# Bias and response rows seeded into PSUM by ScalarE, and rstd computed for pairs of steps

## What was changed

The response rows and the GLU bias rows (now loaded into all 128 partitions) are copied into the PSUM banks by ScalarE, one copy each per step, and TensorE accumulates onto them; the two response matmuls of the inverse and the two bias matmuls of the GLU are gone, and so are the operations that split the response into two parts. Four matmuls ahead of the first step put the banks into accumulation. GpSimd's layer rstd is computed for two steps at a time, on 128x8 values: its first seven operations in odd steps, for the steps k+3 and k+4, and its last four in even steps, for k+2 and k+3. VectorE takes the statistics of step k+4 between its products and its accumulate. The loop body holds four steps, not two. Ahead of the first step, rstd of steps 0 and 1 is computed together.

```diff
@@ -371,18 +371,24 @@
         def k_par(k):
             return par["u"]
 
+        def k_slot(k, more):
+            return (par["q"] + more) % 4
+
+        def pair_of(k, more):
+            return (k + more) // 2 if isinstance(k, int) else 2 * par["i"] + (par["q"] + more) // 2
+
         def run_steps(eng, step):
 
+            def at(k, q, i=None):
+                par.update(u=q % 2, q=q, i=i)
+                step(k)
             for k in range(4):
-                par["u"] = k % 2
-                step(k)
-            with eng.Fori(2, NL * B // 2 - 2) as i:
-                for u in range(2):
-                    par["u"] = u
-                    step(2 * i + u)
+                at(k, k)
+            with eng.Fori(1, NL * B // 4 - 1) as i:
+                for q in range(4):
+                    at(4 * i + q, q, i)
             for k in range(NL * B - 4, NL * B + 2):
-                par["u"] = k % 2
-                step(k)
+                at(k, k % 4)
 
...
@@ -519,30 +526,45 @@
...
+            def variance(done, w, even, odd, even2, odd2, r, const):
                 pool.tensor_tensor(r[2], even, odd, ALU.add).then_inc(done, 1)
                 pool.tensor_tensor(r[3], even, odd, ALU.subtract).then_inc(done, 1)
...
+                pool.tensor_tensor(r[3], r[7], const[2], ALU.add).then_inc(done, 1)
+
+            def root(done, w, r, const):
                 pool.wait_ge(done, w + 7)
-                pool.tensor_tensor(r[4], r[3], pconst[:, 0, :], ALU.pow).then_inc(done, 1)
...
+                pool.tensor_tensor(r[1], r[5], const[4], ALU.mult).then_inc(done, 1)
+
+            def pair_rows(side):
+                return [lrs[:, side, m, :, :] for m in range(8)], [pconst[:, m, :, :] for m in range(7)]
+
+            def layer_variance(p, slot, side):
+                pool.wait_ge(lstats, 2 * C * (p + 1))
+                s = lstat[:, slot:slot + 2, :, :]
+                variance(lrstd, RSTD * p, s[:, :, :, 1], s[:, :, :, 4], s[:, :, :, 2], s[:, :, :, 5], *pair_rows(side))
+
+            def layer_root(p, side):
+                root(lrstd, RSTD * p, *pair_rows(side))
...
@@ -572,12 +594,14 @@
                     pool.wait_ge(far_step, 2 * k + 1)
                     one = tmps[1][:, :, H:3 * H]
                     pool.tensor_tensor(one, one, tmps[2], ALU.add).then_inc(far_step, 1)
-                if ahead(k, 2):
+                if u == 1 and ahead(k, 3):
                     pool.wait_ge(zn_ready, C * (k + 1))
-                    rstd(lstats, lrstd, k + 2, u)
-                elif k + 2 - NL * B < 2:
-
-                    pool.wait_ge(zn_ready, C * (k + 1))
+                    layer_variance(pair_of(k, 3), k_slot(k, 3), pair_of(par["q"], 3) % 2)
+                elif u == 0 and ahead(k, 2):
+                    layer_root(pair_of(k, 2), pair_of(par["q"], 2) % 2)
+                elif not ahead(k, 2) and k + 2 - NL * B < 2:
+
+                    pool.wait_ge(zn_ready, C * NL * B)
                     rstd(nstats, nrstd, k + 2 - NL * B, u)
...
-            for n in range(2):
-                rstd(lstats, lrstd, n, n)
+            layer_variance(0, 0, 0)
+            layer_root(0, 0)
+            layer_variance(1, 2, 1)
             run_steps(pool, step)
...
@@ -703,30 +728,31 @@
                     act.wait_ge(resp_psum, l + 1)
-                    act.activation(resp_high[:, l, :], ybank[1][:, :], ACT.Identity,
+                    act.activation(resp[:, l, :], ybank[1][:, :], ACT.Identity,
                                    scale=cols[:, l:l + 1]).then_inc(resp_ready, 1)
 
...
+            def make_zn(n, u, pair, side):
+                act.wait_ge(lrstd, RSTD * (pair + 1))
...
-                normalize(zn[:, u, :, :], hb, u, (zn_ready, zn_ready))
...
+                nc.scalar.copy(ybank[u][:, :], of(n, resp)).then_inc(y_seeded, 1)
+
+            def seed_glu(n):
+                rows = b_rows[:, n // B:n // B + 1, :] if isinstance(n, int) else b_rows[:, ds(n // B), :]
+                nc.scalar.copy(glbank[:, :, :].rearrange("p a (c o) -> p (a c) o", c=2),
+                               rows.broadcast_to([P, C, 2 * H])).then_inc(glu_seeded, 1)
+            act.wait_ge(armed, 1)
+            act.wait_ge(small_w, 4)
+            act.wait_ge(resp_ready, NL)
+            seed_y(0, 0)
+            seed_y(1, 1)
+
             def step(k):
                 u = k_par(k)
+                if behind(k, 2):
+                    if at_least(k, 3):
+                        act.wait_ge(glu_ready, k - 2)
+                    seed_glu(k - 2)
                 if ahead(k, 1):
-                    make_zn(k + 1, 1 - u)
+                    make_zn(k + 1, 1 - u, pair_of(k, 1), pair_of(par["q"], 1) % 2)
                 elif k + 1 - NL * B < 2:
                     norm1(k + 1 - NL * B, 1 - u)
                 if behind(k, 1):
@@ -768,6 +812,9 @@
                     if not (isinstance(n, int) and n < 2):
                         act.wait_ge(glu_psum, n - 1)
                     act.activation(y[:, 1 - u, :], ybank[1 - u][:, :], ACT.Gelu_apprx_tanh).then_inc(y_ready, 1)
+                    if behind(k, -1):
+                        act.wait_ge(y_ready, n + 1)
+                        seed_y(k + 1, 1 - u)
                 if behind(k, 2):
                     n = k - 2
...
@@ -958,8 +1005,11 @@
                     pe.matmul(rank[:, c * E:], ones16[:, :], oh16[:, 0:(C - c) * E], start=False, stop=False)
                 pe.matmul(rank, ones16[:, :], cum16[:, :].unsqueeze(1).broadcast_to([P, C, E]),
                           start=False, stop=True).then_inc(rank_psum, 1)
-            pe.wait_ge(ident_ready, 1)
-            pe.wait_ge(resp_split, NL)
+            pe.wait_ge(resp_ready, NL)
+            pe.wait_ge(q8T_ready, B)
+            for bank in (ybank[0][:, :], ybank[1][:, :], glbank[:, 0, :], glbank[:, 1, :]):
+                mm = pe.matmul(bank, ones3[:, :], b_ffn[:, :].unsqueeze(1).broadcast_to([3, C, H]), start=True, stop=True)
+            mm.then_inc(armed, 1)
 
             def step(k):
                 u = k_par(k)
@@ -975,14 +1025,12 @@
                     pe.wait_ge(conv_step, CONV * (n + 1))
-                    if behind(n, 2):
-                        pe.wait_ge(y_ready, n - 1)
-                    pe.matmul(ybank[1 - u][:, :], ident_r[:, :], of(n, resp_high), start=True, stop=False)
-                    pe.matmul(ybank[1 - u][:, :], ident_r[:, :], of(n, resp_low), start=False, stop=False)
+                    pe.wait_ge(y_seeded, n + 1)
                     for c in range(C):
                         for m in range(NK):
                             mm = pe.matmul(ybank[1 - u][:, c * P:(c + 1) * P], acc[:, 1 - u, m, c * H:(c + 1) * H],
-                                           inv[:, m, :], start=False, stop=(c == C - 1 and m == NK - 1))
+                                           inv[:, m, :], start=False, stop=(c == C - 1 and m == NK - 1),
+                                           skip_group_check=True)
                     mm.then_inc(y_psum, 1)
                 if behind(k, 2):
 
@@ -990,18 +1038,13 @@
                     if isinstance(k, int) and k == NL * B + 1:
                         logits(0, 0)
                     pe.wait_ge(y_ready, n + 1)
-                    if not (isinstance(n, int) and n < 1):
-                        pe.wait_ge(glu_ready, n)
-                    dyn = not isinstance(n, int)
-                    wg = w_glu[:, ds(n // B), :].squeeze(1) if dyn else w_glu[:, n // B, :]
-                    bg = b_glu[:, ds(n // B), :].broadcast_to([3, 2, 2 * H]) if dyn \
-                        else b_glu[:, n // B:n // B + 1, :].broadcast_to([3, 2, 2 * H])
+                    pe.wait_ge(glu_seeded, n + 1)
+                    wg = w_glu[:, n // B, :] if isinstance(n, int) else w_glu[:, ds(n // B), :].squeeze(1)
                     for a in range(2):
-                        pe.matmul(glbank[:, a, :], ones3[:, :], bg, start=True, stop=False)
                         for c in range(2):
                             mm = pe.matmul(glbank[:, a, c * 2 * H:(c + 1) * 2 * H],
                                            y[:, u, (2 * a + c) * P:(2 * a + c + 1) * P], wg,
-                                           start=False, stop=(c == 1))
+                                           start=False, stop=(c == 1), skip_group_check=True)
                     mm.then_inc(glu_psum, 1)
                 if isinstance(k, int) and k == NL * B + 1:
...
@@ -1235,10 +1278,9 @@
                 dve.tensor_tensor(v_im[:, u, :, :], vt[:, 2, :, :], vt[:, 3, :, :], ALU.add).then_inc(v_ready, 1)
 
             dve.wait_ge(rows_in, 48)
-            dve.wait_ge(wts_in, 7 * 16)
-            bg = biases_raw[:, 0:NL * 2 * H].rearrange("p (l o) -> p l o", l=NL)
-            ts(bg[:, :, 0:H], bg[:, :, 0:H], 0.5, None, ALU.mult)
-            ts(biases_raw[:, NL * 2 * H:], biases_raw[:, NL * 2 * H:], 0.5, None, ALU.mult)
+            dve.wait_ge(wts_in, 8 * 16)
```

(104 more changed lines are left out.)

16 lines of the change are left out of this document (9 added, 7 removed).

## The computation

```python
for i in range(NL):                       # NL = 4
    z = _layernorm_channels(h, ln_w[i], ln_b[i])
    K = 2.0 * einsum('hn,hnl->hl', C, exp(dtA[:, :, None] * l)).real
    y = irfft(rfft(z, n=2 * L) * rfft(K, n=2 * L))[..., :L]
    y = gelu(y + z * D_skip[:, None])
    out = einsum('oh,bhl->bol', W, y) + bvec[None, :, None]
    h = out[:, :H] * sigmoid(out[:, H:]) + h
```

## The kernel as it stood

| | |
|---|---|
| median of 3 runs | 716.45 us (714.84 to 717.48) |
| profiled execution | 714.75 us, span 712.8 us |
| busy, share of the span | PE 75%, PEld 54%, DVE 73%, ACT 37%, POOL 68% |
| chain that ended last | POOL 28%, PE 22%, DVE 21%, issue 18%, ACT 3%, DMA 3% |
| window 240 to 330 us | PE 90.00, PEld 63.05, DVE 75.67, ACT 29.98, POOL 83.92 us busy, granted clock 1.00 |

### Profiler output for the unedited kernel

One profiled execution on the slowest core, in us unless ns is written; L12 is line 12 of the kernel. 1 busy time (PEld: TensorE's weight loads), 2 busy tenths in 40 slices (PEclk: granted clock), 3 DMA queues, 4 the chain that ended last, 5 costly groups with the idle time before them and its releaser, 6 DMA issues.

```text
span 712.8 us, 11578 instructions
## 1 busy us (share of the span) xinstructions
PE 533.5 (75%) x3001; PEld 381.8 (54%) x3002; DVE 523.3 (73%) x1030; ACT 266.1 (37%) x590; POOL 486.9 (68%) x816
## 2 busy tenths in 40 slices
PE   0046569867999999999999988777666664799910
PEld 0045555544666677766666666444333433788910
DVE  6955577877888888888888865688888988354545
ACT  4977836653233333333333332322233311333321
POOL 2034472565999999999999998478877753165545
PEclk9998779978999999999999999987887898799965
DMA  8000003001000000000000000000000001687862
GB/s 285 5 1 1 1 5 118 1 0 60 0 1 0 0 0 0 0 0 0 0 0 0 1 0 2 0 16 15 15 16 15 15 15 42 170 248 225 245 171 101
DMA packets 23036, 31.89 MB, mean 45 GB/s; under 512 B 3412, under 2 KB 14292, under 8 KB 22488
## 3 DMA queue, kind: packets, MB, share of 16 engines
q1 hardware_dynamic: 14072, 15.46, 6.7%
q10 hardware_dynamic: 6624, 11.28, 5.6%
q0 software_dynamic: 2304, 4.74, 1.9%
HBM read 24.03 MB, written 7.43 MB: 44 GB/s over the span
## 4 chain that ended last, share of the span: by engine, by line
POOL 28%; PE 22%; DVE 21%; issue 18%; ACT 3%; DMA 3%; POOLq 1%; DVEq 1%; ACTq 1%; SPq 1%
PE glbank L1092 5%; POOL rs L529 4%; DVE arena L1420 3%; POOL x_sorted L613 3%; POOL rs L540 3%; POOL arena L518 3%; POOL arena L574 3%; POOL arena L570 2%; PE zbank L972 2%; PE zbank L875 2%; PE zbank L877 2%; ACT arena L711 2%; PE xbank L1082 1%; PE zbank L1082 1%; PE glbank L1002 1%
## 5 line engine op out<-in xcount | busy, mean ns | idle before, releaser
L1420 DVE TENSOR_TENSOR arena<-zbank,spectra 128x384 f32<-128x384 f32 (+3 forms) x128 | 139.1, 1148 | 13.8 <-PE zbank L972 12.7
L711 ACT ACTIVATE arena<-arena,rs 128x128 f32 (+1 forms) x160 | 66.0, 483 | 167.2 <-POOL rs L545 167.2
L972 PE MATMUL zbank<-arena,const 128*128 128x512 f32 x192 | 90.3, 607 | 5.9 <-DVE arena L1420 5.9
L984 PEld LDWEIGHTS ybank<-const,arena 128*128 128x128 f32 x768 | 92.3, 195 | 2.7
L984 PE MATMUL ybank<-const,arena 128*128 128x128 f32 x768 | 92.5, 278 | 0.0
L1002 PE MATMUL glbank<-w_glu,arena 128*128 (+1 forms) x256 | 73.3, 409 | 0.0
L875 PE MATMUL zbank<-arena 128*32 128x64 f32 x128 | 22.1, 276 | 63.9 <-POOL arena L518 63.9
L1427 DVE TENSOR_TENSOR arena<-arena 128x1152 f32<-128x1152 f32 x32 | 43.5, 1360 | 35.8 <-POOL arena L574 35.8
L518 POOL COPY arena<-arena 32x256 f32<-32x256 f32 x32 | 26.8, 839 | 61.1 <-DVE arena L1235 59.4
L634 POOL DMA_INDIRECT y_routed<-arena,ids x40 | 38.3, 959 | 41.9 <-ACT arena L852 41.6
L574 POOL TENSOR_TENSOR arena<-arena 128x768 f32<-128x768 f32 x32 | 57.9, 1808 | 3.5 <-DVE arena L1420 0.9
(11 more groups left out here) (222 smaller groups left out, 1248.0 us busy)
## 6 DMA issues: line engine op xcount, KB each, us to landing
routed<-in_w_routed ACTq DMA_DIRECT2D x42, 256.0 KB
arena<-x_sorted SPq DMA_DIRECT2D x40, 64.5 KB
routed<-in_x SPq DMA_DIRECT2D x1, 2048.0 KB, 10.5
arena<-in_x SPq DMA_DIRECT2D x1, 2048.0 KB, 8.0
arena<-y_routed SPq DMA_DIRECT2D x8, 256.0 KB, 5.2
out<-arena SPq DMA_DIRECT2D x8, 256.0 KB, 2.0
const<-in_const SPq DMA_DIRECT2D x1, 1088.0 KB, 5.0
routed<-in_w_routed SPq DMA_DIRECT2D x1, 1024.0 KB, 4.8
```

What stands on the lines that cost most here:

```text
L711: act.activation(out[:, c, :], src[:, c, :], ACT.Identity, scale=rs[:, u, 0, c:c + 1], bias=rs[:, u, 1, c:c + 1]).then_inc(done[c == C - 1 ...
L972: mm = pe.matmul(zbank[:, m, :], fwd[m], zn[:, u, :, :], start=True, stop=True)
L984: mm = pe.matmul(ybank[1 - u][:, c * P:(c + 1) * P], acc[:, 1 - u, m, c * H:(c + 1) * H], inv[:, m, :], start=False, stop=(c == C - 1 and ...
L1420: dve.tensor_tensor(dst.rearrange("p k (c h) -> p k c h", c=n), zbank[:, :, 0:n * H].rearrange("p k (c h) -> p k c h", c=n), sp_d.unsqueez ...
```

## On the chip

Faster: a run takes 3.2% less time than it did.

The changed kernel takes 693.52 us (691.98 to 694.28) where the kernel before takes 716.68 us beside it: a ratio of 0.968, interval 0.965 to 0.970. Its profiled execution took 694.28 us. First its page: the span, the busy time of the engines and the chain that ended last, by engine.

A forecast was written before the change was run, and what follows sets the result against it. The prediction took TensorE, GpSimd and VectorE to bound the layer step, each falling to about 7.2 us. It summed -32 - 3 + 4.5 = -30 us, from 716.4 to 686 us, range 677 to 700 us.

The forecast's parts named there:

- TensorE by 1.3 us of a step: Layer step: TensorE loses two response and two bias matmuls, 0.66 + 2 x 0.32 = 1.3 us; 7.25 us stay.
- GpSimd by half of its rstd: Layer step: one set of GpSimd operations serves two steps, halving rstd per step; about 7.2 us stay.
- ScalarE has room for its copies: Layer step: ScalarE takes on two copies, having idle time and room of a step for each.
- VectorE's gain: Layer step: statistics go where VectorE waits for the far sum; at most 1.34 us go, about 7.2 us stay.
- The step: Layer stage: 8.55 us falls to about 7.2 us on all three engines, estimated 7.5 with handoffs no longer overlapping.
- 31 intervals between steps: Layer stage: 1.05 us less in each of 31 intervals, 32 us in all.
- the last ones: Last steps, where GpSimd delays the accumulate most: an estimated further 3 us saved.
- the start: Ahead of the stage: step 0 waits for rstd of steps 0 and 1 together, about 4.5 us later.
- The rival: Layer stage: TensorE, no longer filled, gets the lower clock; matmuls lengthen, about 725 us; chance of slower 0.03.

The follow-up runs named there:

- the seeding alone: Kernel before with only ScalarE writing response and bias rows into PSUM, TensorE's four matmuls of a step gone; 716.41 us, ratio 1.0015.

## Review

### Why the prediction was right, and where its sum was off

**The cause.** Before the change two engines filled the step of 8.52 us at once. In the stretch from 240 to 385 us TensorE was busy for all of the 145 us and GpSimd for 135.28 (columns: PE, PEld, DVE, ACT, POOL, then the granted clock, the DMA share and GB/s):

```profile
...
240.00:385.00 145.00, 145.00 (x718) 100.58 (x717) 120.99 (x174) 46.95 (x102) 135.28 (x240) 1.00 0.00 0
...
```

GpSimd went through rstd (4.4 us a step), the residual (1.3) and the two far sums, which add the far products ahead of VectorE's accumulate (1.0 and 1.8), and none of its rows in this stretch names a wait. Relieving one engine alone left the step where it was: with only the matmuls of the bias and response rows replaced by ScalarE's copies it took 8.51 us and the kernel 716.4, with only rstd in pairs and the statistics moved it took 8.48 and the kernel 715.0, against 8.52 and 715.7 before. Together they gave 7.58 and 693.5. The prediction had all three engines fall, TensorE by 1.3 us of a step, GpSimd by half of its rstd and VectorE by a wait; it did not say that one alone would gain nothing, but it rested on no engine being left behind, and the runs bear that out. That ScalarE has room for its copies (1.02 and 0.59 us a step) was right too: it is busy for 84 of 145 us in the changed kernel.

**The moved statistics.** The prediction put VectorE's gain at up to 1.34 us, the time it waited for the far sum, by moving the statistics into that wait. With this alone the kernel took 716.7 us, so it gave nothing. In the changed kernel it is needed all the same, for another reason than the one given: rstd in pairs waits in odd steps for the statistics of the step four ahead. With the statistics of the changed kernel put back at the end of VectorE's part, GpSimd waits 2.85 us for them, its far sum comes late, and the kernel takes 705.3 us.

**The step.** All three engines were said to come to 7.2 us and the step, by estimate, to 7.5. It is 7.58. TensorE's work is 138.31/145 x 7.58 = 7.2 us, VectorE's 7.0, and GpSimd's only 6.3 (7.9 before), less than the 7.2 put on it. What sets the step now is a round trip of two engines over one buffer, `zbank`, which holds one step: VectorE's products read it for 4.35 us, 0.05 to the transform, TensorE's transform writes it for 2.84, 0.32 to the next products, together 7.56. That the estimate of 7.5 came so near is in part luck, since the prediction reached it by handoffs added to 7.2 us of work and not by this sum. With 0.9 us a step of TensorE's work taken away (a third of the inverse left out) the time stayed at 694.6 us. That shows that TensorE's work doesn't set the step; that the round trip does is read from the timeline, in which the four parts fill the step and each of the two engines waits for the other once, and from the chain that ended last, which names products and transform for 12% of the span each (3% and 2% before). No run shortened the round trip.

**The sum.** Forecast were -32 us for 31 intervals between steps, 3 us more for the last ones and +4.5 for the start, together -30 and 686 us. Cut at the accumulates, the profiled executions show -0.2 for the first three intervals, -22.6 for the steps 3 to 27, -6.0 for the last four, +8.8 for the start, -0.3 behind the stage: -20.3 us (the medians differ by 23). The last four intervals came near what was put on them, 4 x 1.05 + 3 = 7.2 us. Two terms were mis-sized.

The first is the gain of a step, 0.94 us and not 1.05, which was counted for all intervals, while the first three gained nothing together. Before they took 9.05, 7.38 and 8.51 us, where they were not full yet; after 9.99, 7.35 and 7.35. The first of them lost 0.9 us: step 1's transform took 5.46 us from 178.38 on, all of it at a granted clock of 0.50, where before it took 4.51 us from 169.99 on and the clock was back at 1.00 at 174.

The second is the start. It was put at the 4.5 us by which rstd of the first pair ends later (161.80 against 157.30), and that part was right. It reached TensorE through ScalarE's order: a copy of the part ahead stands there behind the normalization of step 0, TensorE waited 5.87 us for that copy, and its last matmuls ahead of the stage began at 164.00 and not 159.51. Behind them, on the way to the first accumulate, came 1.8 us of the four matmuls (166.54 to 168.36), 1.9 us by which step 0's transform took longer (5.49 us, 3.54 before, 2.84 in the full steps), 0.1 of the matmuls ahead, and 0.4 between the products and the accumulate, where the statistics now stand; together, unrounded, the 8.8 us. The longer transform goes with the clock. From 150 us on the granted clock was 0.50 (1.2 GHz) in both kernels, so it was not the wait of 5.87 us that brought it down. Before, TensorE worked without a gap from 159.51 and the clock was 1.00 (2.4 GHz) from 164 to 168 us, ahead of the transform's end; in the changed kernel TensorE worked from 164.00, the clock was still 0.50 from 164 to 173 us, and nearly all of the transform lay in that stretch.

With rstd of step 0 computed alone, all else as changed, the kernel took 687.2 us: the step was the same 7.58 us and the first accumulate came 4.25 us earlier. The profiled executions differ by up to 2.4 us ahead of the stage, so it is better counted from the last copy of a response row there: 23.9 us to the first accumulate before, 32.4 in the changed kernel, 27.0 with rstd of step 0 alone, 26.7 with the seeding alone, 30.0 with the pairing and the statistics alone. So of the 8.5 us of late start the pairing holds 5.4 to 6.1 and the seeding 2.8 to 3.1, and the two nearly add up. That the clock lengthened the transform is read from the rows; no run separates it from the rest.

The four matmuls have a reason in the Trainium skill's page "PSUM — Partial Sum Buffer" (section on the matmul accumulator): writes of ScalarE neither set nor clear the bits by which a matmul adds or overwrites, and a matmul adds onto such data where an earlier matmul has left them set. No run here leaves these matmuls out.

**The rival.** A slower kernel, of about 725 us, was to come from TensorE losing its clock once it waits; no row gives the 725. From 195 us to the end of the full steps the granted clock was 1.00, as before, with TensorE waiting 0.3 to 0.4 us in each step, and still 1.00 with waits of 1.2 to 1.3 us a step, where a third of the inverse was left out.

### What to carry to other kernels

When two engines are both full in a step, a change to one alone shows no gain and says nothing against it; look for the second engine whose rows follow each other without a wait, and relieve both before judging. The next limit can then be no engine but a buffer with one copy: add up the two uses and two hand-overs, and compare with each engine's work. Work that is batched over steps in a loop also batches its first instance, ahead of the loop, where nothing hides it: kept unbatched there, it gave back 6.3 us here (687.2 against 693.5).

### What had not been expected of the hardware

GpSimd's small operations of rstd take 0.20 us on 128x8 values as on 128x4, but the power takes 1.65 us instead of 1.02. And an operation of 0.20 us that starts just after VectorE's accumulate takes 1.2 to 1.4 us and ends with it (1.34 us from 348.72 on in the kernel before); beside the products, which read `zbank` from PSUM, none is drawn out so. The Trainium skill's page "GPSIMD Engine Reference" (section 1, Specifications) says that GpSimd shares its SBUF interfaces with VectorE and contends with VectorE's instructions that have two SBUF inputs; the accumulate is one, and the trace agrees.
